# A recommender tower on one core: pair products stored by group, layer 1 in blocks, moment banks emptied by two engines

### Which function is being tuned?

```python
e = stack([tbl_f[ids[:, f]] for f in range(26)], axis=1)        # (512, 26, 32)
x1 = einsum('bik,bjk,hij->bhk', e, e, W1) + b1[None, :, None]   # h = 128
x2 = einsum('bik,bjk,hij->bhk', x1, e, W2) + b2[None, :, None]
z = sum(concatenate([x1, x2], axis=1), axis=-1)                 # (512, 256)
h = maximum(concatenate([z, dense_ctx], axis=1) @ W_top1 + b_top1, 0)   # 272 -> 512
h = maximum(h @ W_top2 + b_top2, 0)                                     # 512 -> 256
y = h @ W_top3                                                          # 256 -> 1
```

### What was edited?

PT is stored group by group, so that the values of one group that TensorE takes as weights are neighbours. W_top1 is used in blocks of 128 outputs instead of every fourth; the loads of W_top2 and b_top1 follow this order. From tile 1 on, VectorE copies every second moment bank, after its pair products of that tile; a semaphore of its own counts them.

```diff
-        PT = sb("PT", [P, NS, NG])
+        PT = sb("PT", [P, NG, NS])
...
+        def act_units(n):
+            first = min(n, UNITS)
+            return first + (n - first + 1) // 2
+        def dve_units(n):
+            return n - act_units(n)
+        def by_act(u):
+            return u < UNITS or u % 2 == 0
+        def wait_emptied(eng, n):
+            eng.wait_ge(c_sb, act_units(n))
+            if dve_units(n):
+                eng.wait_ge(c_sbv, dve_units(n))
+        def moments_out(copy, u):
+            t, n = u // UNITS, u % UNITS
+            C, rows = ((CA, MA), (CB, MB))[n // NB]
+            g0 = (n % NB) * GP
+            dst = C[t % 2][0:rows, :, :].rearrange("s j (q g) -> s g q j", q=Q)[:, g0:g0 + GP, :, :]
+            src = bank[u % RING][0:rows, 0:GP * Q * F].rearrange("s (g q j) -> s g q j", g=GP, q=Q)
+            return copy(dst, src)
...
-            sp.dma_start(wt2[:, :, :], x["W_top2"].rearrange("(p c) o -> p c o", c=C1)).then_inc(top_in, 16)
+            sp.dma_start(wt2[:, :, :], x["W_top2"].rearrange("(c p) o -> p c o", c=C1)).then_inc(top_in, 16)
...
-                nc.vector.transpose(e[:, a:b, :].rearrange("p f g -> p (f g)"),
-                                    E[:, t, lo:hi, :].rearrange("p f k -> p (f k)")).then_inc(e_ok, 1)
+                nc.vector.transpose(e[:, :, a:b].rearrange("p g f -> p f g"), E[:, t, lo:hi, :]).then_inc(e_ok, 1)
...
-                                                     e[rows, a:b, :].rearrange("p f g -> p g f"))
+                                                     e[rows, :, a:b])
...
-                    last = nc.vector.tensor_tensor(PT[:, base + off(n):base + off(n) + n, :], e[:, 0:n, :],
-                                                   e[:, n:n + 1, :].to_broadcast([P, n, NG]), ALU.mult)
+                    last = nc.vector.tensor_tensor(PT[:, :, base + off(n):base + off(n) + n], e[:, :, 0:n],
+                                                   e[:, :, n:n + 1].to_broadcast([P, NG, n]), ALU.mult)
...
+            def moments(t):
+                if t >= 2:
+                    dve.wait_ge(f_done, t - 1)
+                for n in range(UNITS):
+                    u = UNITS * t + n
+                    if not by_act(u):
+                        dve.wait_ge(c_ps, u + 1)
+                        moments_out(nc.vector.tensor_copy, u).then_inc(c_sbv, 1)
...
             pairs(1)
+            moments(1)
             for t in range(2, T):
                 pairs(t)
+                moments(t)
             l1_out(T - 1)
...
-                                              PT[rows, e + lo:e + hi, :].rearrange("p f g -> p g f"))
+                                              PT[rows, :, e + lo:e + hi])
...
-                    if u >= RING:
-                        pe.wait_ge(c_sb, u - RING + 1)
+                    if u >= RING and by_act(u - RING):
+                        pe.wait_ge(c_sb, act_units(u - RING + 1))
+                    if u >= RING and not by_act(u - RING):
+                        pe.wait_ge(c_sbv, dve_units(u - RING + 1))
...
-                                                PT[:, lo:lo + m, g], BD[t % 2][:, g, :], start=True, stop=True)
+                                                PT[:, g, lo:lo + m], BD[t % 2][:, g, :], start=True, stop=True)
...
-                    nc.tensor.matmul(bank[c][:, 0:P], wt1[:, 0, c::C1], z[:, 0, :], start=False,
+                    nc.tensor.matmul(bank[c][:, 0:P], wt1[:, 0, c * P:(c + 1) * P], z[:, 0, :], start=False,
                                      stop=True).then_inc(l1_ps, 1)
```

More of the change, by code:

```diff
@@ L176, in dlrm_cin_tower @@
         c_sb = sem("c_sb")
+        c_sbv = sem("c_sbv")
         g_in = [sem(f"g_in{i}") for i in range(2)]
@@ L266, in _ @@
                 for half in range(2):
-                    sp.wait_ge(c_sb, UNITS * t + NB * (half + 1))
+                    wait_emptied(sp, UNITS * t + NB * (half + 1))
                     for n in MOVES:
@@ L300, in _ @@
             pool.wait_ge(f_done, t - 1)
-            pool.wait_ge(c_sb, UNITS * t + NB)
+            wait_emptied(pool, UNITS * t + NB)
             for n in G_LATE[:-GB]:
                 g_move(pool, t, n, g_in_pool)
-            pool.wait_ge(c_sb, UNITS * T)
+            wait_emptied(pool, UNITS * T)
             for n in G_LATE[-GB:]:
@@ L315, in link @@
                 dve.wait_ge(chain, links[0])
-            nc.vector.memset(PT[:, ONE, :], 1.0)
+            nc.vector.memset(PT[:, :, ONE], 1.0)
             for i in range(2):
@@ L364, in side @@
                 base = half * PB
-                return PT[:, base + (EA, EB)[half]:base + (EA, EB)[half] + HF, :], base, half
+                return PT[:, :, base + (EA, EB)[half]:base + (EA, EB)[half] + HF], base, half
             def fields(t, p):
@@ L393, in products @@
                 sq = base + SQ[half]
-                last = nc.vector.tensor_tensor(PT[:, sq + a:sq + b, :], e[:, a:b, :], e[:, a:b, :], ALU.mult)
+                last = nc.vector.tensor_tensor(PT[:, :, sq + a:sq + b], e[:, :, a:b], e[:, :, a:b], ALU.mult)
                 for n in range(max(a, 1), b):
-                    last = nc.vector.tensor_tensor(PT[:, base + off(n):base + off(n) + n, :], e[:, 0:n, :],
-                                                   e[:, n:n + 1, :].to_broadcast([P, n, NG]), ALU.mult)
+                    last = nc.vector.tensor_tensor(PT[:, :, base + off(n):base + off(n) + n], e[:, :, 0:n],
+                                                   e[:, :, n:n + 1].to_broadcast([P, NG, n]), ALU.mult)
                 last.then_inc(pair_ok, 1)
@@ L512, in _ @@
             act.dma_start(wt1d[:, :], x["W_top1"][2 * P:, :]).then_inc(wt1d_in, 16)
-            act.dma_start(bt1[:, :], x["b_top1"].rearrange("(p c) -> p c", c=C1)).then_inc(bt1_in, 16)
+            act.dma_start(bt1[:, :], x["b_top1"].rearrange("(c p) -> p c", c=C1),
+                          allow_slow_non_contiguous=True).then_inc(bt1_in, 16)
             def empty(plan, first):
@@ L567, in moments @@
                     u = UNITS * t + n
[L568 to L573, removed]
+                    if by_act(u):
+                        act.wait_ge(c_ps, u + 1)
+                        moments_out(nc.scalar.copy, u).then_inc(c_sb, 1)
             def z_out(t):
@@ L637, in fill @@
                             pe.wait_ge(wt1d_in, 16)
-                        last = nc.tensor.matmul(ps[:, 0:T * P], wt1d[:, j::C1], dT[:, :], start=True, stop=True)
+                        last = nc.tensor.matmul(ps[:, 0:T * P], wt1d[:, j * P:(j + 1) * P], dT[:, :], start=True, stop=True)
                     elif kind == "D":
@@ L685, in moments @@
                         last = nc.tensor.matmul(bank[u % RING][0:m, i * Q * F:(i + 1) * Q * F],
-                                                PT[:, lo:lo + m, g], BD[t % 2][:, g, :], start=True, stop=True)
+                                                PT[:, g, lo:lo + m], BD[t % 2][:, g, :], start=True, stop=True)
                     last.then_inc(c_ps, 1)
             def final_cross(t, h):
-                pe.wait_ge(c_sb, UNITS * t + NB * (h + 1))
+                wait_emptied(pe, UNITS * t + NB * (h + 1))
                 if h == 0 and t == 0:
@@ L727, in layer1 @@
                 for c in range(C1):
-                    nc.tensor.matmul(bank[c][:, 0:P], wt1[:, 1, c::C1], z[:, 1, :], start=True, stop=False)
+                    nc.tensor.matmul(bank[c][:, 0:P], wt1[:, 1, c * P:(c + 1) * P], z[:, 1, :], start=True, stop=False)
                 pe.wait_ge(z1_ok, t + 1)
                 for c in range(C1):
-                    nc.tensor.matmul(bank[c][:, 0:P], wt1[:, 0, c::C1], z[:, 0, :], start=False,
+                    nc.tensor.matmul(bank[c][:, 0:P], wt1[:, 0, c * P:(c + 1) * P], z[:, 0, :], start=False,
                                      stop=True).then_inc(l1_ps, 1)
```

### What does the profiler show before the change?

The page is one execution under the profiler, slowest core; times in us unless marked ns, Lnnn a source line. Parts: engine busy times, 40 slices in busy tenths (PEclk is TensorE's granted clock), DMA queues, the critical chain, the costliest instruction groups (busy, mean ns, idle before and its releaser), DMA issues.

```text
span 209.1 us, 3136 instructions
## 1 busy us (share of the span) xinstructions
PE 186.2 (89%) x1141; PEld 176.7 (84%) x1141; DVE 91.2 (44%) x397; ACT 109.2 (52%) x173; POOL 113.5 (54%) x114
## 2 busy tenths in 40 slices
PE   1998991599999957999999888999997899999995
PEld 0466991599999957999999888999997789999994
DVE  5599956799993356604421064043300730000011
ACT  2347992155666295346566724556691346554011
POOL 4777777799777787777777777776000000101100
PEclk9999999599999996999999997999999999999999
DMA  6860000000221110001211100012010000010100
GB/s 138 299 208 13 17 13 13 14 8 3 42 34 15 39 18 13 14 14 22 43 25 33 29 13 15 13 24 42 11 26 10 0 0 0 14 32 6 35 0 2
DMA packets 9515, 6.85 MB, mean 33 GB/s; under 512 B 4465, under 2 KB 8680, under 8 KB 9372
## 3 DMA queue, kind: packets, MB, share of 16 engines
q1 hardware_dynamic: 5868, 4.81, 8.7%
q0 software_dynamic: 3456, 1.80, 5.2%
q10 hardware_dynamic: 176, 0.03, 0.1%
HBM read 4.93 MB, written 0.00 MB: 24 GB/s over the span
## 4 chain that ended last, share of the span: by engine, by line
PE 64%; POOL 12%; ACT 6%; SPq 6%; issue 5%; DMA 4%; DVE 1%; ACTq 0%
PE bank L685 44%; POOL E L294 12%; PE bank L694 6%; ACT BD L558 4%; PE bank L728 4%; PE bank L731 4%; SPq L273 3%; DMA G<-CB 2%; SPq L244 2%; PE bank L717 2%; PE bank L665 2%; PE bank L740 2%; DMA idx<-in_ids_dram 1%; DMA E<-in_tbl_dram,idx 1%; PE bank L703 1%
## 5 line engine op out<-in xcount | busy, mean ns | idle before, releaser
L294 POOL DMA_INDIRECT E<-in_tbl_dram,idx x104 | 110.5, 1063 | 33.3 <-issue 31.4
L685 PE MATMUL bank<-BD,PT 128*105 128x104 f32 (+1 forms) x512 | 92.9, 346 | 6.8 <-DVE BD L382 6.8
L685 PEld LDWEIGHTS bank<-BD,PT 128*105 128x105 f32 (+1 forms) x512 | 92.3, 273 | 7.5 <-issue 7.5
L573 ACT COPY CA<-bank 105x416 f32<-105x416 f32 x32 | 27.7, 865 | 33.8 <-PE bank L685 33.8
L573 ACT COPY CB<-bank 104x416 f32<-104x416 f32 x32 | 27.8, 869 | 17.9 <-PE bank L685 17.3
L420 DVE TENSOR_TENSOR late<-bank,hd 128x128 f32<-128x128 f32 x16 | 4.7, 291 | 57.5 <-PE bank L731 57.3
L396 DVE TENSOR_TENSOR PT<-PT 128x32 f32<-128x32 f32 (+5 forms) x96 | 28.4, 365 | 0.0
L375 DVE STREAM_TRANSPOSE PT<-E 128x416 f32<-128x416 f32 (+3 forms) x16 | 6.0, 387 | 49.6 <-PE bank L685 34.5
L558 ACT COPY BD<-PT 32x416 f32<-32x416 f32 (+2 forms) x36 | 22.8, 634 | 9.0 <-DVE PT L375 8.6
L237 POOL DMA_DIRECT2D G<-CA x1 | 0.6, 576 | 36.0 <-ACT CA L573 36.0
L537 ACT COPY late<-bank 128x352 f32<-128x352 f32 (+1 forms) x27 | 12.4, 458 | 3.8 <-PE bank L633 2.1
(11 more groups left out here) (69 smaller groups left out, 161.0 us busy)
## 6 DMA issues: line engine op xcount, KB each, us to landing
CA<-in_L_rec_W_dram SPq DMA_DIRECT2D x1, 1664.0 KB, 7.5
E<-in_tbl_dram,idx POOLq DMA_INDIRECT x104, 2.4
wt<-in_W_top_dram SPq DMA_DIRECT2D x2, 512.0 KB, 8.3
G<-CA SPq DMA_DIRECT2D x20, 32.5 KB
w<-in_L_rec_W_dram SPq DMA_DIRECT2D x1, 338.0 KB, 8.5
CA<-CA SPq DMA_DIRECT2D x4, 40.0 KB
G<-CB SPq DMA_DIRECT2D x6, 26.0 KB
CB<-CB SPq DMA_DIRECT2D x4, 37.5 KB
```

Source lines behind the costliest of these rows:

```text
L294: pool.indirect_dma_start(out=E[:, t, f, :], out_offset=None, in_=x[f"tbl_{f}"][:, :], in_offset=bass.IndirectOffsetOnAxis(ap=idx[:, t, f: ...
L573: nc.scalar.copy(dst, src).then_inc(c_sb, 1)
L685: last = nc.tensor.matmul(bank[u % RING][0:m, i * Q * F:(i + 1) * Q * F], PT[:, lo:lo + m, g], BD[t % 2][:, g, :], start=True, stop=True)
```

### How fast was the old version?

| | before |
|---|---|
| time, median of 3 runs | 211.63 us (211.52 to 211.83) |
| profiled execution: span | 209.1 us |
| TensorE matmul busy | 186.2 us, 89% |
| VectorE busy | 91.2 us, 44% |
| ScalarE busy | 109.2 us, 52% |
| GpSimd busy | 113.5 us, 54% |
| chain that ended last, TensorE's share | 64% (44% line 685) |
| chain that ended last, GpSimd's share | 12% |

### Did it help?

The edit saved 12.8% of the run time.

The changed kernel takes 184.68 us (median of 4 runs, 183.49 to 185.92) against 211.66 us: 27.0 us less, a ratio of 0.8722 with a 95% interval of 0.8672 to 0.8771. Its profiled execution took 183.83 us, with a span of 182.0 us.

A forecast was written before the change was run, and what follows sets the result against it. TensorE set the pace before; afterwards the gathers were to hold tile 3's start. Gains of 19 us up to it, 11 in tile 3 and 1.5 in its layer 1, minus 2, make 29.5 less: 182 us, range 175 to 191.

The forecast's parts named there:

- The pace of the products: Second moments on TensorE: with neighbouring weights, a matmul falls from 181 to about 95 ns, 11 us less a tile.
- The gathers as the new limit: Start of tile 3's products: GpSimd's last gather allows none before about 149 us, so 19 of 26 us are gained.
- The part after tile 3's start: Tile 3 itself: its products give 11 us and its layer 1 about 1.5 us.
- The 2 us taken back: Taken off the sum of 31.5 us for a lower granted clock and VectorE reaching its first bank late.
- ScalarE as a limit without VectorE's help: Moment banks: ScalarE alone would limit, 0.87 us a bank against 0.76 us of products; with VectorE it wouldn't.
- Tile 0 giving little: Tile 0: little gain, as VectorE's work on the weights bounds its end.

### Why the prediction came out right

The forecast was 182 us, range 175 to 191; 184.68 us was measured. The main cause is that the pair products, used by TensorE as weights, now lie next to each other instead of 128 bytes apart: a tile's 128 product instructions take 12.03 us instead of 23.1. The new order alone, with one engine on the banks and layer 1 as before, took 186.45 us where the kernel before took 211.38. The second engine alone brought nothing (211.02 us), and layer 1 in blocks alone 4.4 us (206.99).

**The pace of the products, right.** It was to fall from 181 to about 95 ns, read from a group of the same trace with neighbouring weights (112 ns for 128 columns). It is 94 ns. Two stretches of 23 us were to shrink ahead of tile 3; only tile 2's stands among the lines read beforehand, but tile 1's 128 instructions took 22.8 us in two pieces (2.77 and 20.07), so the sum holds. The other strides agree: layer 1, 16 bytes apart, took 234 ns a matmul instruction and takes 111 (0.89 us for 8) in blocks, and layer 2, which wasn't changed, takes 119 ns (1.91 us for 16) with weights 8 bytes apart, nearly the pace of neighbours. The Trainium skill has a reason in "SBUF — State Buffer", section "Door 1: The DMA port swizzle": the memory is read in lines of 16 bytes, each new line costs, and full pace needs at least two hits a line. By that rule 8 bytes is free and 16 bytes isn't, and the traces agree, 119 against 234 ns. The step of 4 float32 that the same note of the Trainium skill calls free is 16 bytes, and there the 234 ns speak against it. That lines of the memory are the mechanism is the note's account; the runs show only the paces at the four spacings.

**The gathers as the new limit, right in kind, 4.5 us short.** Tile 3's products were to start at about 149 us, 4.7 us after the last gather begins at 144.31. They started at 153.51, again 4.7 us after the last gather, but that one began at 148.78. I took GpSimd's time over unchanged from the trace before; in this one two gathers took 3.14 and 3.15 us instead of 0.94, both during VectorE's pair products, and that is 4.4 of the 4.5 us. That the 4.7 us came out twice is luck. I had counted the 2.4 us to landing from the gather's end, but they run from its begin; from the begin of the last gather to its rows in BD it took 3.5 us (152.30 - 148.78). The other 1.2 us were spent elsewhere: TensorE's program has layers 1 to 3 of tile 2 before the products of tile 3, and layer 3 ended only at 153.5 us. Those layers waited for z, which ScalarE made only after copying earlier rows of tile 3, landed at 143.7 us, into BD. With plain loads in place of the gathers of tiles 1 to 3 the changed kernel took 164.93 us, and the kernel before 211.21 us: the gathers hide some 19 us of a gain of 46 us, and cost the kernel before nothing (211.21 against 211.47 us).

**The part after tile 3's start, right.** It was to shrink by 12.5 us, 11 for the products and 1.5 for layer 1. It went from 41.1 (209.1 - 168.0) to 28.5 us (182.0 - 153.5), 12.6 less.

**The 2 us taken back, too few and in the wrong place.** The 4.5 us of the later gathers are what was lost; I gave the 2 us to a lower clock and to VectorE coming late to its first bank. VectorE held nothing up: tile 3's products run 12.03 us without an idle gap. The clock did fall. These rows have two stretches of the changed kernel: the busy time of TensorE, of its weight loads, of VectorE, ScalarE and GpSimd, TensorE's granted clock (1.00 is 2.4 GHz), the DMA share and GB/s:

```profile
142.60:153.50 10.90, 6.34 (x37) 5.74 (x36) 6.32 (x26) 4.12 (x12) 5.60 (x6) 0.65 0.08 11
153.50:165.50 12.00, 12.00 (x130) 11.99 (x130) 7.65 (x11) 6.91 (x9) 0.58 (x1) 1.00 0.06 12
```

The fall came at about 140.1 us, behind idle stretches of only 1.50 and 0.70 us: the last 10 sums into z took 2.50 us, against 1.28 in tile 3. The clock stayed at 0.50 while TensorE sat idle for 3.8 us before 146.42, so layer 1 of tile 2 ran at the lower level, 1.2 GHz: 8 instructions in 2.07 us, against 0.89 us in tile 3. It rose at about 150.3 us, after TensorE had been busy from 146.42 on. Layer 1 took 3.6 us so, against 2.0 in tile 3. This lies on the chain that ended last, but the last rows were in BD only at 152.3 us, so it can have cost no more than the 1.2 us up to 153.51. The Trainium skill, "TensorE: Matmul & The Clock Gate", section "What's actually happening", says that throttled is the default and activity releases it. The low clock over the idle stretch and its rise behind the busy one agree.

**ScalarE as a limit without VectorE's help, wrong.** I took 0.87 us for a bank from the mean of one copy. Back to back, 8 copies take 6.0 us, 0.75 each, which is TensorE's own pace (12.03 / 16), so ScalarE alone may be faster still. The change without the split took 182.83 us, no slower than with it; the split by itself gave 211.02 against 211.38 us. It didn't harm the forecast, since two engines were enough as well.

**Tile 0 giving little, right for another reason.** I said that VectorE's work on the weights bounds its end. Its last sums into z in fact ended some 7 us sooner (69.5 against 76.3 us). The gain was lost afterwards: layer 1 waited 5.02 us behind ScalarE's copies of tile 1's fields, and the products of tile 1 waited 4.40 us for VectorE's adds, behind tile 1's last gathers. So tile 1 started only 0.8 us earlier. With plain loads in place of the gathers it started 11.6 us earlier than in the kernel before with plain loads (72.24 against 83.88 us): about 7.6 us by tile 0's sums, 2.0 us by layer 1, and 2.0 us because ScalarE's 8 copies from PT into BD took 3.94 instead of 5.97 us, which I hadn't counted.

### What carries over to other kernels?

Look at the spacing of what TensorE takes as weights: 8 bytes apart cost next to nothing here, 16 bytes twice, and another group of the same trace with neighbours tells the pace to expect. Before summing up a gain, draw the line that can't move, here a gather every 1.25 us from the start, and let each stage begin no earlier than it; the line itself can get slower when other engines' work slides over it. Look, too, at what else stands ahead of a stage in its engine's program. Take an engine's pace from a row of work back to back, not from the mean of one instruction: 0.87 us a copy was 0.75 us in a row.

### What did the runs show of the hardware?

- Weight loads of float32 don't get slower beyond a spacing of 16 bytes by much: 234 ns for 128 weights 16 bytes apart, 181 ns for 105 weights 128 bytes apart, which is 1.8 and 1.7 ns a weight.
- A gather that GpSimd issues can take 2.5 to 3.2 us instead of 0.94 when it meets a burst in which VectorE multiplies two operands in SBUF for 3.5 us in a row. When it strikes is largely a matter of where in the burst the gather begins. From tile 1 on, over six traces with gathers, each of the five that began 1.20 to 1.23 us into a burst of 12 took 3.14 or 3.15 us. Of the seven that began 1.80 to 1.82 us into one, five took 2.51 or 2.52 us and two took 1.20. All ten that were held ended about 4.3 us after the burst began, 0.8 us after its end. Begun at other points, none took more than 1.25 us. The order of PT isn't needed for it: the kernel before had one (2.52 us at 74.16), and the kernel with layer 1 in blocks alone, which has the old order, had two. But the longer ones came only with the new order, and why the bursts and gathers fall together as they do was not isolated. The Trainium skill, "SBUF — State Buffer", section "Who interferes with whom", says that such an operation takes the read interface that VectorE shares with GpSimd, but infers that descriptor generation isn't held by it. The 3.14 us here speak against that inference.
- Transposes on VectorE that write rows of PT group by group take longer (538 ns mean against 387), and ScalarE's copies from PT into BD take less (426 against 634). With the old order and VectorE on the banks they took 384 and 641 ns, so it is the order. Both have a small share of the chain that ended last: the copies 2%, the transposes less than 1%.
